# Chunk stage of a fused codebook, spectral mixer and expert kernel: taps on units of four batches, residual rows of odd batches by VectorE

### Which function is being tuned?

```python
def _causal_conv(x, dw, pw):                  # x: (B, nc, 29, D), real or imaginary part
    xp = jnp.pad(xc, ((0, 0), (0, 0), (KS - 1, 0)))          # KS = 7
    y = jax.lax.conv_general_dilated(xp, dw, ..., feature_group_count=D)
    y = jax.nn.gelu(y, approximate=False)
    y = jnp.einsum('ncl,oc->nol', y, pw)

Xh = jnp.fft.rfft(chunks, axis=2)
X_low, X_high = Xh[:, :, :4], Xh[:, :, 4:]
A_r, A_i = attention(X_low.real), attention(X_low.imag)
H_r, H_i = _causal_conv(X_high.real, dw_r, pw_r), _causal_conv(X_high.imag, dw_i, pw_i)
g = sigmoid(chunks.mean(axis=2) @ gate_w.T)
A_high = complex(H_r * g, H_i * g) + X_high
Y = irfft(concatenate([alpha * A_low + (1 - alpha) * X_low, A_high]))
h = h + Y                                     # h: code rows gathered by index
h = h + moe(layernorm(h))                     # 64 experts, top 8, capacity 256
```

### What does the change do?

Batches are grouped in units: unit 0 and unit 8 have one pair (two batches), the others two pairs (four batches). Tap 0 and taps 1 to 6 work on a whole unit, 128 x 464 elements an instruction, and `convolve` is cut into 24 steps that are spread over the pairs of the unit before. `high` and one of the two `conv` buffers grow; the other `conv` buffer lies where the weights `o_w` are loaded later, and `tokens` has 13 buffers, two of them in `att` and three in the place of the attention weights, so those weights are loaded later. For odd batches the identity product is left out, and VectorE adds the residual rows (`add_rows`) and writes `z`; for even batches TensorE and ScalarE do it as before. Spectra run up to ten batches ahead, GELU is issued right behind the last taps of a unit, and at unit borders mixing stands in front of the inverse. VectorE's first taps wait until the gathers of the first six batches have been issued. The diff is cut to its core.

```diff
     W_RING, X_RING, Y_RING = 4, 6, 3
-    RING, LANE = 8, 32
-    BATCHES, PAIRS = B, B // 2
+    RING, LANE = 13, 32
+    BATCHES, PAIRS, UNITS = B, B // 2, B // 4 + 1
     INV = 1.0 / float(np.sqrt(HD))
+    CONV_STEPS = 4 * (TAPS - 1)
     with Stage(nc, "m") as st:
         pads_zeroed = st.sems("pads_zeroed")[0]
         rows_gathered = st.sems(" ".join(f"rows_gathered{i}" for i in range(RING)))
         (q_mm, k_mm, v_mm, q_copied, k_copied, v_copied, scores_mm, max_ready, exp_done, divided, prob_turned, probs_act, probs_dve,
...
             round0 = Area(same.sb("round0", [P, 4096], F32R))
-        arena = st.sb("arena", [P, 24576])
+        arena = st.sb("arena", [P, 25088])
         weights = Area(arena)
         q_w, k_w, v_w = (weights.take(DH, n) for n in (NH * HD, NKV * HD, NKV * HD))
         o_w = k.o_w
         chunk = Area(arena, weights.at)
-        tokens = [chunk.take(2, 2 * D) for _ in range(RING)]
-        high = [chunk.take(DH, 2, 2, 4, PAD + HIGH) for _ in range(2)]
-        conv = [chunk.take(DH, 2, 8, HIGH) for _ in range(2)]
+        tokens = [chunk.take(2, 2 * D) for _ in range(8)]
+        in_att = [Area(k.att, i * 4 * D).take(2, 2 * D) for i in range(2)]
+        in_weights = [Area(arena, i * 4 * D).take(2, 2 * D) for i in range(3)]
+        assert weights.at >= 3 * 4 * D and RING == 13 and BATCHES - 2 * RING == 6
+        tokens = tokens[4:] + in_att + tokens[:4] + in_weights
+        high = [chunk.take(DH, 2, 4, 4, PAD + HIGH) for _ in range(2)]
+        conv = [chunk.take(DH, 2, 16, HIGH)]
+        conv.append(Area(k.o_w.rearrange("p c n -> p (c n)")).take(DH, 2, 16, HIGH))
         act_in = [chunk.take(DH, 2, 4, 2, LANE) for _ in range(2)]
...
             return max(2 * g - 1, 0), min(2 * g + 1, PAIRS)
+        def place(s):
+
+            unit = (s // 2 + 1) // 2
+            return unit, s - 2 * twos(unit)[0]
+
+        def z_done(eng, s):
+            if s >= 0:
+                eng.wait_ge(z_odd if s % 2 else z_even, s // 2 + 1)
+
         def need(eng, sem, step):
...
             sp.wait_ge(dft_done, 8)
-            for w, name in ((q_w, "q_T"), (k_w, "k_T"), (v_w, "v_T"), (o_w, "o_T")):
-                sp.dma_start(w[:, :, :], d[name].rearrange("(c p) n -> p c n", p=P)).then_inc(k.c_loaded, 16)
             for w, name in ((k.route, "route_T"), (k.shared, "shared_T"), (k.down, "down_T")):
                 sp.dma_start(w[:, :, :], d[name].rearrange("(c p) n -> p c n", p=P)).then_inc(k.d_loaded, 16)
             sp.dma_start(k.bias[:, :], d["e_bias"].partition_broadcast(P)).then_inc(k.d_loaded, 16)
+            z_done(sp, BATCHES - 7)
+            for w, name in ((q_w, "q_T"), (k_w, "k_T"), (v_w, "v_T")):
+                sp.dma_start(w[:, :, :], d[name].rearrange("(c p) n -> p c n", p=P)).then_inc(k.c_loaded, 16)
+            need(sp, gelu_done, PAIRS - 2)
+            sp.dma_start(o_w[:, :, :], d["o_T"].rearrange("(c p) n -> p c n", p=P)).then_inc(o_loaded, 16)
             def load(e):
...
                 if s >= RING:
-                    pool.wait_ge(back_mm, s - RING + 1)
+                    if (s - RING) % 2 == 0:
+                        pool.wait_ge(back_mm, s - RING + 1)
+                    else:
+                        z_done(pool, s - RING)
                     pool.sem_inc(k.pool_waited, 1)
                 for t in range(2):
                     nc.gpsimd.indirect_dma_start(tokens[s % RING][:, t, :], None, k.table[:, :],
                                                  bass.IndirectOffsetOnAxis(ap=k.idx[:, s * 2 + t:s * 2 + t + 1], axis=0),
                                                  bounds_check=CODES - 1).then_inc(rows_gathered[s % RING], 16)
+                if s == 5:
+                    pool.sem_inc(rows_issued, 1)
             pool.wait_ge(k.trash_zeroed, 1)
...
                 pe.wait_ge(gated, s + 1)
-                need(pe, z_done, s - 2)
-                nc.tensor.matmul(back_ps[:, s % 2, :], k.idft_high[:, :], mix[s % 2][:, :], start=True, stop=False)
-                nc.tensor.matmul(back_ps[:, s % 2, :].rearrange("p (t n) -> p t n", t=2), k.ident,
-                                 tokens[s % RING][:, :, D:2 * D], start=False, stop=True).then_inc(back_mm, 1)
+                z_done(pe, s - 2)
+                mm = nc.tensor.matmul(back_ps[:, s % 2, :], k.idft_high[:, :], mix[s % 2][:, :], start=True, stop=s % 2 == 1)
+                if s % 2 == 0:
+                    mm = nc.tensor.matmul(back_ps[:, 0, :].rearrange("p (t n) -> p t n", t=2), k.ident,
+                                          tokens[s % RING][:, :, D:2 * D], start=False, stop=True)
+                mm.then_inc(back_mm, 1)
             def q_product(g, pairs=range(NH // 2)):
                 if pairs[0] == 0:
-                    pe.wait_ge(k.c_loaded, 16 * 4)
+                    pe.wait_ge(k.c_loaded, 16 * 3)
                     if g == 0:
...
             pe.wait_ge(k.b_loaded, 16 * 3)
-            for s in range(4):
+            for s in range(6):
                 spectrum(s)
                 if s == 1:
                     gate_up(0)
             gate_turn(0)
             gate_turn(1)
-            for pair in range(PAIRS):
+            mixing(0)
+            spectrum(6)
+            mixing(1)
+            spectrum(7)
+            gate_up(1)
+            gate_turn(2)
+            inverse(0)
+            gate_turn(3)
+            spectrum(8)
+            spectrum(9)
+            for pair in range(1, PAIRS):
                 s = 2 * pair
-                spectrum(s + 4)
+                spectrum(s + 8)
                 mixing(s)
                 if pair == PAIRS - 2:
                     q_product(0)
-                spectrum(s + 5)
-                inverse(s - 1)
-                if pair % 2 == 0:
+                if pair % 2 == 1:
+                    inverse(s - 1)
+                    spectrum(s + 9)
+                else:
+                    spectrum(s + 9)
+                    inverse(s - 1)
                     gate_up(pair // 2 + 1)
...
                     return
-                pair, u = s // 2, s % 2
+                unit, u = place(s)
                 act.wait_ge(dft_done, s + 1)
                 spec = spec_ps[:, :, 0:2 * SPEC].rearrange("p c (t n) -> p c t n", t=2)
                 nc.scalar.activation(k.low_T[:, :, s * 2 * LOWC:(s + 1) * 2 * LOWC].rearrange("p c (t n) -> p c t n", t=2),
                                      spec[:, :, :, 0:LOWC], ACT.Copy).then_inc(low_copied, 1)
-                need(act, conv_done, pair - 2)
+                need(act, conv_done, unit - 2)
                 for c in range(DH):
                     for t in range(2):
-                        ins = nc.scalar.activation(high[pair % 2][:, c, :, u, 2 * t:2 * t + 2, PAD:],
+                        ins = nc.scalar.activation(high[unit % 2][:, c, :, u, 2 * t:2 * t + 2, PAD:],
                                                    spec[:, c, t, LOWC:].rearrange("p (r q l) -> p r q l", r=2, l=HIGH), ACT.Copy)
                 ins.then_inc(high_copied, 1)
-            def tap0(pair):
-                if pair >= PAIRS:
+            def tap0(unit):
+                if unit >= UNITS:
                     return
-                act.wait_ge(high_copied, 2 * pair + 2)
-                need(act, gelu_done, pair - 2)
+                first, end = twos(unit)
+                n = 2 * (end - first)
+                act.wait_ge(high_copied, 2 * end)
+                if unit >= 2:
+                    need(act, gelu_done, twos(unit - 2)[1] - 1)
                 for c in range(DH):
                     for r in range(2):
-                        last = nc.scalar.activation(conv[pair % 2][:, c, r, :, :],
-                                                    high[pair % 2][:, c, r, :, :, 0:HIGH].rearrange("p u q l -> p (u q) l"),
-                                                    ACT.Copy, scale=dw[:, r, c, 0:1])
-                last.then_inc(first_tap, 1)
+                        nc.scalar.activation(conv[unit % 2][:, c, r, 0:4 * n, :],
+                                             high[unit % 2][:, c, r, 0:n, :, 0:HIGH].rearrange("p u q l -> p (u q) l"),
+                                             ACT.Copy, scale=dw[:, r, c, 0:1]).then_inc(first_tap, 1)
             def gate_tanh(g):
...
                     return
-                act.wait_ge(conv_done, pair + 1)
+                unit, u = place(2 * pair)
+                act.wait_ge(conv_done, unit + 1)
                 need(act, mixed, pair * 2 - 3)
-                nc.scalar.activation(act_in[pair % 2][:, :, :, :, :, 0:HIGH].rearrange("p c r u a l -> p (c r u a) l"),
-                                     conv[pair % 2][:, :, :, :, :].rearrange("p c r q l -> p (c r q) l"), ACT.Gelu
+                nc.scalar.activation(act_in[pair % 2][:, :, :, :, :, 0:HIGH].rearrange("p c r u a l -> p (c r) (u a) l"),
+                                     conv[unit % 2][:, :, :, 4 * u:4 * u + 8, :].rearrange("p c r q l -> p (c r) q l"), ACT.Gelu
```

(121 more changed lines are left out.)

### Where does the old version spend its time?

How to read it: one execution, slowest core, us unless ns; L and a number is a source line. 1 busy time by engine, 2 the same in 40 slices (tenths; PEclk the granted TensorE clock), 3 DMA queues, 4 the chain that set the end, 5 groups by cost and what they waited for, 6 DMA issues and landing times.

```text
span 1122.7 us, 16694 instructions
## 1 busy us (share of the span) xinstructions
PE 894.2 (80%) x5192; PEld 696.2 (62%) x5192; DVE 666.0 (59%) x2176; ACT 513.5 (46%) x1249; POOL 531.6 (47%) x461
## 2 busy tenths in 40 slices
PE   5999488999999999999999976766666565576661
PEld 4888355666668886888888855555545444455451
DVE  6777487999948878799889974223222232222310
ACT  4112355766566656776777642323233232233320
POOL 3221655656200000122222216878777778887773
PEclk9999599999999999999999987888788998988886
DMA  6111443333100000122222256777766777867763
GB/s 219 38 38 56 141 143 124 101 98 97 46 1 11 1 1 1 43 86 86 86 86 86 86 174 132 155 147 151 141 143 145 146 154 149 148 145 146 153 126 37
DMA packets 66258, 114.10 MB, mean 102 GB/s; under 512 B 8256, under 2 KB 46016, under 8 KB 66176
## 3 DMA queue, kind: packets, MB, share of 16 engines
q0 software_dynamic: 29776, 55.07, 26.4%
q1 hardware_dynamic: 36400, 58.03, 15.8%
HBM read 72.84 MB, written 40.24 MB: 101 GB/s over the span
## 4 chain that ended last, share of the span: by engine, by line
PE 40%; POOL 18%; issue 18%; ACT 5%; DMA 4%; DVE 3%; POOLq 1%; DVEq 0%; ACTq 0%
POOL out_rows L711 9%; POOL z L700 8%; PE m_ps_B L942 8%; PE m_ps_A L953 5%; PE m_ps_B L779 4%; PE m_ps_A L738 3%; PE m_ps_B L925 3%; PE m_ps_B L789 2%; PE m_ps_A L808 2%; PE m_ps_A L889 2%; PE m_ps_B L790 2%; DMA out_rows<-z,scatter_idx 2%; DMA m_arena<-code_table,idx 1%; ACT m_arena L1228 1%; PE m_ps_A L765 1%
## 5 line engine op out<-in xcount | busy, mean ns | idle before, releaser
L711 POOL DMA_INDIRECT out_rows<-z,scatter_idx x128 | 204.8, 1600 | 60.7 <-issue 48.0
L1609 DVE TENSOR_TENSOR z<-m_ps_B,z 128x256 f32<-128x256 f32 x64 | 27.2, 424 | 295.1 <-PE m_ps_B L1025 290.1
L1010 PE MATMUL m_ps_A<-const,z 128*128 128x128 f32 x256 | 47.3, 313 | 143.0 <-DMA z<-token_rows,gather_idx 143.0
L700 POOL DMA_INDIRECT z<-token_rows,gather_idx x128 | 137.0, 1070 | 43.5 <-issue 38.5
L1025 PE MATMUL m_ps_B<-z 128*128 128x256 f32 x512 | 156.7, 461 | 0.7 <-ACT z L1264 0.7
L1378 DVE SCALAR_TENSOR_TENSOR m_arena<-m_arena,bw_dw 128x232 f32<-128x232 f32 x384 | 144.9, 451 | 13.5 <-ACT m_arena L1141 13.5
L648 POOL DMA_INDIRECT m_arena<-code_table,idx x64 | 110.6, 1728 | 66.7 <-PE m_ps_B L790 48.0
L1025 PEld LDWEIGHTS m_ps_B<-z 128*128 128x128 f32 x512 | 120.6, 241 | 31.9 <-ACT z L1264 9.2
L1264 ACT ACTIVATE z<-m_ps_A 128x512 f32<-128x512 f32 x64 | 38.2, 597 | 207.4 <-PE m_ps_A L1010 207.4
L1010 PEld LDWEIGHTS m_ps_A<-const,z 128*128 128x128 f32 x256 | 30.3, 154 | 151.6 <-DMA z<-token_rows,gather_idx 151.3
L662 POOL TENSOR_SCALAR m_arena<-m_arena 128x4 f32<-128x4 f32 x16 | 3.9, 243 | 206.4 <-DVE m_arena L1463 206.4
(11 more groups left out here) (178 smaller groups left out, 1969.9 us busy)
## 6 DMA issues: line engine op xcount, KB each, us to landing
z<-in_experts SPq DMA_DIRECT2D x64, 384.0 KB, 4.1
token_rows<-m_arena SPq DMA_DIRECT2D x16, 648.0 KB, 3.5
out_rows<-m_arena SPq DMA_DIRECT2D x16, 512.0 KB, 4.7
code_table<-z SPq DMA_DIRECT2D x16, 256.0 KB, 2.0
z<-in_codes_T SPq DMA_DIRECT2D x4, 512.0 KB, 8.0
z<-token_rows,gather_idx POOLq DMA_INDIRECT x128, 4.2
out_rows<-z,scatter_idx POOLq DMA_INDIRECT x128, 3.9
z<-in_tok_W SPq DMA_DIRECT2D x4, 256.0 KB, 5.8
```

Source lines behind the costliest of these rows:

```text
L700: nc.gpsimd.indirect_dma_start(ex[s % X_RING][:, hf, :], None, k.token_rows[:, :], bass.IndirectOffsetOnAxis(ap=k.gather_idx[:, s, hf:hf + ...
L711: nc.gpsimd.indirect_dma_start(out[:, :], bass.IndirectOffsetOnAxis(ap=k.scatter_idx[:, s, hf:hf + 1], axis=0), ey[s % Y_RING][:, hf, :], ...
L1010: mm = nc.tensor.transpose(ex_ps[s % 2][:, h * CAP + hf * P:h * CAP + (hf + 1) * P], ex[s % X_RING][:, hf, h * P:(h + 1) * P], k.ident)
```

### What were the times without the change?

| what | value |
|---|---|
| three runs | 1124.48, 1127.32, 1128.91 us |
| profiled execution | 1124.5 us, its span 1122.7 us |
| TensorE busy | 894.2 us (80%) |
| VectorE busy | 666.0 us (59%) |
| ScalarE busy | 513.5 us (46%) |
| GpSimd busy | 531.6 us (47%) |
| 200 to 240 us of the span | PE 38.88, DVE 37.23, ACT 25.92, POOL 26.22 us busy of 40.00 |
| 240 to 280 us of the span | PE 39.44, DVE 37.80, ACT 28.08, POOL 25.39 us busy of 40.00 |

### What was predicted before the run?

TensorE, with VectorE close behind, was taken to bound the chunk stage. The terms -13 - 5 - 4 + 3 + 5 + 3 = -11 us, none given back later, led to 1116 us, between 1106 and 1126.

### Faster or slower?

The edit cost 0.81% of the run time.

The change made the kernel slower. Against 1129.18 us before, the median after is 1139.91 us (20 runs each); the ratio is 1.0081, with a 95% interval of 1.0063 to 1.0099. The prediction was 1116 us.

A forecast was written before the change was run, and what follows sets the result against it.

The forecast's parts named there:

- The steady gain: Chunk stage, steady pairs: TensorE loses one identity product of 0.87 us per pair; 15 pairs give 13 us.
- TensorE's 9.9 us a pair: Chunk stage: TensorE's predicted time per pair after losing one identity product, against 10.8 us a pair before.
- VectorE under TensorE: Chunk stage: twelve 464-element instructions make 6.8 us; with gates and row addition VectorE needs 8.8 us a pair, under TensorE's 9.9.
- The start: Start of the chunk stage: losses of 3 us for waiting first taps, 5 us for larger taps, 3 us for held gathers.
- held gathers and doubled taps: Stage start: gathers for batches 6 to 9 held up, 3 us; first pair carries taps of four batches, not two, 5 us.
- The first taps now wait about 3 us.: Stage start: VectorE's first taps wait for the gathers of six batches, a loss of about 3 us.
- The deeper ring: Spectrum at 171.98 us: more token buffers and later attention weights remove a gather wait and some slow products, saving 5 us.
- Early spectra: Chunk stage: spectra made early fill idle TensorE time and save 4 us at the end.
- the first term: Chunk stage: the saving from identity products left out on TensorE, 0.87 us in each of 15 pairs, 13 us.
- The late attention weights: Attention weights loaded later: they should land before they are used; no loss was counted.
- The rival: Whole chunk stage: gathers starve under longer taps, spectra wait in TensorE's order, 22 us become a loss, 1136 us; slower 0.09.

### Why was the prediction wrong?

The forecast was 11 us faster and the runs showed 9 us slower, a gap of 20 us. The main cause is the order of work in ScalarE's queue, which the change set anew. Mending that order at the start and at the unit borders (with one mixing moved ahead of a spectrum on TensorE) took 1.2% (about 14 us) off the changed kernel and turned the ratio to before from 1.0081 into 0.9960. The prediction priced TensorE's and VectorE's instructions and never followed ScalarE's queue. The description of the change has GELU "issued right behind the last taps of a unit"; in ScalarE's queue a first tap of a later unit stood in front of it.

- **The steady gain, 13 us for 15 identity products of 0.87 us (TensorE's addition of the residual rows, left out for odd batches).** The size was nearly right: with the product put back, a unit of two pairs took 1.5 us more in one kernel and 1.7 us more in another, 0.75 to 0.87 us a product. What failed is the step "TensorE's 9.9 us a pair". A unit took 21.44 us after, against 21.58 us before, because at each unit border the gate copy stood behind the first tap of the next unit and GELU, and TensorE's transposes waited 1.40 us for it. With gate copy and GELU put in front of the first tap the unit took 20.1 us, 10.05 us a pair.
- **VectorE under TensorE.** The direction held, the size was small: taps of 464 elements cost 3.76 / 6 = 0.63 us in a stream and not 0.57, so twelve make 7.5 us and not 6.8. The estimate took its second width from the gate, which reads PSUM: 0.685 us for 512 elements, while a tap of 464 elements took 0.698 us. It cost little in the steady part, where TensorE was the slower engine. At the end, with no spectra left, it was VectorE that set the pace: from 286 to 299 us the chain of waits runs through its taps.
- **The start, 3 + 5 + 3 = 11 us of loss.** The changed kernel lost 18.2 us by the mixing of batch 4 (166.3 to 184.5 us). The prediction named held gathers and doubled taps. What it missed is that GELU of unit 0 waited from 139.1 to 149.5 us and GELU of unit 1 from 163.2 to 171.3 us behind unpacking and first taps of later batches. Putting those GELUs in front, and the mixing of batch 2 ahead of a spectrum, brought batch 6 forward by 7.0 us and the time down by about 6 us. Letting the gathers of batch 5 land before the taps moved batch 0 by 2.4 us and batch 6 not at all. With both orders mended batch 4 came at 175.4 us, 9.1 us behind before and near the 11 us forecast. VectorE then idled 4.63 and 7.12 us in front of the taps of units 1 and 2, whose first taps need the spectra of four batches each. That this wait makes the rest of the loss was not tested.
- **"The first taps now wait about 3 us."** They did not wait: they began at 130.15 us (130.33 before the change), before the twelfth gather ran at 132.91, and that gather was then held for 7.11 us.
- **The deeper ring, 5 us.** It held as far as traces show: TensorE's wait for a gather at 172 us of the kernel before is gone, and the lag behind the kernel before shrinks by 6.4 us from the mixing of batch 4 to that of batch 5, from 18.2 to 11.9 us in the changed kernel and from 9.1 to 2.7 us with both orders mended. No run changed the ring alone.
- **Early spectra, 4 us at the end.** Mostly missed. From the mixing of batch 24 to that of batch 31 the kernel took 39.2 us before and 35.6 us after, but most of this is the identity products again, which the first term had counted: with them put back the same stretch took 38.2 us, and 37.5 us with the orders mended as well. So 1.0 to 1.7 us are left for the early spectra; VectorE's taps, named above, were the limit there in the changed kernel. The late attention weights cost a wait of only 0.85 us.
- **The rival, 1136 us: gathers held up under the longer taps in the whole stage, with spectra waiting for them.** Its time came near by luck, its mechanism did not show: in the steady part no spectrum waits for a gather.

With both orders mended, the ratio of 0.9960 (0.9927 to 0.9992) is about 4.5 us of gain and not the 11 us forecast. In its trace the mixing of batch 31 comes 9.2 us earlier than before and the store of token rows 8.1 us. Whether the rest is spread of the expert stage, whose length from that store to the end differs by up to 10 us between single traces (648.8 to 659.2 us), was not settled.

### What carries over to other kernels?

When a change regroups work, write down the queue of every engine around one border, the idle engines' too, and ask of each short instruction that frees a buffer what it now stands behind. An engine that was busy 60% of the time added 1.40 us to each unit of 21.4 us by 0.6 us of copying queued behind 3.5 us of other work. When two terms of a sum may count the same time, as the left out products and the faster end did here, put one of them back alone and see what is left of the other. At the start of a pipeline, work for later units must not stand in front of the first unit's last step.

### What did the runs show of the hardware?

GpSimd's count for "gathers issued" ran ahead of the gathers: placed behind twelve of them, it let VectorE start at 130.15 us, while the eleventh gather ran at 131.41 and the twelfth at 132.91 us. Such a count is no proof that they have run.

Some gathers that met a stream of taps (both inputs in SBUF) were held until VectorE paused or ran a gate, which has one input in PSUM: 10.09 us before, 7.11 us after, and 14.10 us (139.91 to 154.01) with the taps started late, ending with the gate of 153.41 to 154.10. Not every gather under taps is held: in the first streams one to three went through in 1.0 to 1.2 us before one was held, and under the stream of wide taps from 146.48 to 153.94 us of the changed kernel five in a row took 1.01 to 1.53 us. What decides it is not shown. The Trainium skill, "SBUF — State Buffer", section "Who interferes with whom", says that a VectorE instruction with two SBUF inputs contends with a GpSimd instruction that reads SBUF. The held gathers of 7 to 14 us agree with that, the ones that slipped through do not show it.

The granted clock of 150 to 200 us was 0.89 after and 0.97 before. From 165 to 172 us of the changed kernel TensorE was busy for 3.12 of 7.00 us, and from 172 to 178 us the granted clock was 0.50, the lower of its two levels (1.2 GHz). The mixing of batch 2 took 3.68 us there, at 172.36, and the mixings of the steady part took 1.95 us at a clock of 1.00. With the order of the start mended it took 1.95 us too, at a clock of 1.00. So the wait at the start was paid for twice, as idle time and as slow products behind it.
